# A memset between GpSimd's indirect transfers in a four-layer graph network kernel

## Chip, cores and metric

The kernel runs on one core of a Trainium2 chip. The metric is the device time of one execution in microseconds (us). It is given as the median of three executions; the profile is that of one of them.

## The reference

A graph of 6250 nodes with 128 features and 100000 edges, sorted by target node, goes through four layers. Each takes relu(layernorm(x)) and adds its result to x.

```
edge_index = jnp.stack([src, dst])
h = jnp.maximum(_layernorm(x, axis=-1), 0.0)
x = x + _L0_gnn_ref(h, edge_index, ...)      # two rounds of normalised neighbour sums, then two linear maps
h = jnp.maximum(_layernorm(x, axis=-1), 0.0)
x = x + _L1_gnn_ref(h, edge_index, edge_attr_128, ...)   # attention over edges, 8 heads, segment softmax
h = jnp.maximum(_layernorm(x, axis=-1), 0.0)
x = x + _L2_gnn_ref(h, edge_index, ...)      # two rounds of mean over neighbours with linear maps
h = jnp.maximum(_layernorm(x, axis=-1), 0.0)
x = x + _L3_gnn_ref(h, edge_index, ...)      # per edge a softmax over three gates, sum over edges
```

In attention an edge needs the key and value row of its source node, in the last layer the row of its source node with the logits of its gates. Both are gathers by `src` and sums by `dst`.

## The kernel before

Edges are cut into 782 tiles of 128. Three stages send indirect transfers from the queue of GpSimd (POOL), one for each tile, 128 rows each:

- **Scatter.** An adjacency matrix is kept in HBM (`d_adj`), in 52 blocks of rows. VectorE (DVE) counts pairs of equal keys, batch by batch (16 tiles a batch, `same_dve`), ScalarE (ACT) turns the counts into bfloat16 (`counts_act`), and POOL scatters the counts of each tile into `d_adj` (`scatter_pool`, L494). SP first fills `d_adj` with zeros. SP's queue reads the blocks back (`dense_sp`) once enough parts of four tiles have landed (`parts_landed`), and TensorE (PE) multiplies them with the node features (L819). This dense pass runs four times: twice in the first layer, twice in the third; only the first of them waits for the scatter.
- **Attention.** POOL gathers 1 KB rows of keys and values from `tab_kv` into `rows` (`att_pool`, L1289), 832 gathers in 208 parts of four. Four parts fit into the ring, so part n waits until DVE has used part n - 4 (`kv_done`). The parts fall into seven stretches; behind each, DVE works out running maxima before it goes on. PE multiplies, DVE scores, SP loads the edges' attributes and stores and loads the values. Behind the last gather follow a tail of sums and the end of the layer.
- **Gate pass.** POOL gathers rows of `tab_gate` (`gathers`, L376), again 832 in 208 parts with a ring of four parts (`gate_msg`). PE, ACT and DVE make gates and messages and sum them.

Each engine takes its instructions in order. On POOL's queue the order is: scatters of batches 0 to 12, fourteen gathers of edge rows (L2048), scatters of batches 13 to 48, the gathers of attention with one large memset behind the first four parts (L1292), the tail, the end of attention, the gathers of the gate pass, the end. `address` holds the scatter's targets and is not used after it; `small_flat` holds small values of other stages.

Two waits depend on a table in SBUF: ACT's on the zero fills (L640) and SP's on the landed parts (L768). Both load the value into a register with `value_load`; the other tables are read through the helper `registers` (L355).

Of the kernel before, what the change touches and what calls it, by code (L numbers as in the profile page):

```python
# [6 lines left out]
P = 128  # L7
# [5 lines left out]
TILES = -(-EDGES // P)  # L13
# [8 lines left out]
STEPS = TURNS * TURN  # L22
# [6 lines left out]
TILE_PARTS = -(-TILES // U)  # L29
# [9 lines left out]
BATCH_TILES = BATCH * U  # L39
# [6 lines left out]
ZERO_GROUPS = VBLOCKS // ZERO_GROUP  # L46
assert ZERO_GROUPS * ZERO_GROUP == VBLOCKS
FIRST_BATCHES = 13
TILE_CHUNKS = -(-TILES // P)
CHUNKS = -(-STEPS // P)  # L50
STEP_PAD = CHUNKS * P
# [32 lines left out]
def wait(engine, sem, value):  # L84

    if not (isinstance(value, int) and value <= 0):
        engine.wait_ge(sem, value)
# [53 lines left out]
def program(nc, a, out):  # L141
    F32, I32, BF16 = mybir.dt.float32, mybir.dt.int32, mybir.dt.bfloat16
    ALU, ACT, AX = mybir.AluOpType, mybir.ActivationFunctionType, mybir.AxisListType
    PE, DVE, SP, ACTIVATION = (mybir.EngineType.PE, mybir.EngineType.DVE, mybir.EngineType.SP,
                               mybir.EngineType.Activation)
    ds = bass.ds

    with ExitStack() as ctx:
# [9 lines left out]
        def part(buffer, at, shape, dtype=F32):  # L158

            size = int(np.prod(shape)) * (2 if dtype == BF16 else 4) // 4  # L160
            v = buffer[:, at:at + size]
            if dtype != F32:
                v = v.bitcast(dtype)
            if len(shape) > 1:
                names = "abc"[:len(shape)]
                v = v.rearrange(f"p ({' '.join(names)}) -> p {' '.join(names)}", **dict(zip(names[1:], shape[1:])))
            return v
# [33 lines left out]
        address = sb("address", [P, COLS], I32)  # L201
# [6 lines left out]
        parts_row = step_rows[V_ROW:V_ROW + 1, 3 * P:3 * P + VBLOCKS]  # L208
# [30 lines left out]
        small_flat = small[:].rearrange("p a b -> p (a b)")  # L239
# [52 lines left out]
        minus = part(acc_flat, weigh_at + 4 * P + COLS + 2 * BATCH_TILES, (BATCH_TILES,))  # L292
        counted_all = part(value_flat, 0, (COLS,))
        place_col = part(t_flat, 0, (COLS,), I32)
        key_rows = part(h_flat, 0, (2, BATCH_PAIRS, PAIR))
        same = part(hot_flat, 0, (BATCH_TILES, PAIR), BF16)
        v_tops = part(t_flat, COLS, (VBLOCKS,))
# [5 lines left out]
        zero_need_row = zero_need[0:1, :]  # L303
# [29 lines left out]
        def sem(name):  # L333
            if name not in sems:
                sems[name] = ctx.enter_context(nc.semaphore(name))
            return sems[name]
# [18 lines left out]
        def registers(engine_type, row, at, count, top):  # L355

            _, values = nc.values_load_multi_w_load_instructions(
                row[0:1, ds(at, count)], engines=[engine_type], min_val=0, max_val=top,
                skip_runtime_bounds_check_because="the tables are clamped when they are made")
            return values  # L360
# [7 lines left out]
        def gathers(pool, k, table, width, sources, free):  # L368

            for n in range(GATHER_TURNS[k] * PARTS):  # L370
                r = n % PARTS
                if n >= PARTS:
                    free(n - PARTS)
                for u in range(U):
                    at = n * U + u
                    pool.indirect_dma_start(rows[:, r * U + u, 0:width], None, table,  # L376
                                            bass.IndirectOffsetOnAxis(sources[:, at:at + 1], 0)).then_inc(rows_in[r], 16)

        def step_hot(free=lambda i, r: None):

# [103 lines left out]
        def scatter_pool(pool, first, last):  # L484

            for n in range(first * BATCH, last * BATCH):
                r = n % PARTS
                if n % BATCH == 0:
                    pool.wait_ge(sem("counts_ready"), n // BATCH + 1)
                if n >= PARTS:  # L490
                    pool.wait_ge(adj_out[r], 16 * U * (n // PARTS))
                    pool.sem_inc(sem("parts_landed"), 1)
                for tile in range(n * U, min((n + 1) * U, TILES)):
                    pool.indirect_dma_start(d_adj, bass.IndirectOffsetOnAxis(address[:, tile:tile + 1], 0),  # L494
                                            counts[:, tile:tile + 1], None).then_inc(adj_out[r], 16)

        def scatter_end(pool):

# [123 lines left out]
        def counts_act(act):  # L622

            def load(m, half):
                act.dma_start(key_rows[:, half].rearrange("p q e -> p (q e)"),
                              d_keys[ds(m * BATCH_PAIRS, BATCH_PAIRS), :].rearrange("q e -> (q e)").partition_broadcast(P)).then_inc(key_in[half], 16)
            act.wait_ge(sem("asked"), ASKED.index("pairs_ready") + 1)
            act.dma_start(d_keys.rearrange("(c p) e -> p c e", p=P), pair_count).then_inc(sem("keys_out"), 16)
            act.wait_ge(sem("keys_out"), 16)
            act.wait_ge(sem("asked"), ASKED.index("keys_ready") + 1)  # L630
            for m in range(2):
                load(m, m)
            act.wait_ge(sem("memory_set"), 4)
            act.wait_ge(sem("addresses"), 1)

            def batch(m, half, ahead=True, real=P):
                act.wait_ge(sem("targets_ready"), m + 1)
                if ahead:
                    load(m + 2, half)
                need = act.value_load(zero_need_row[0:1, ds(m, 1)], min_val=1, max_val=ZERO_GROUPS)  # L640
                act.wait_ge(sem("zeroed"), need)
                act.sem_inc(sem("turn"), 1)
                if real == P:
                    nc.scalar.activation(counts[:, ds(m * BATCH_TILES, BATCH_TILES)], counted(m), ACT.Copy).then_inc(sem("counts_ready"), 1)
                else:
                    first, tail = m * BATCH_TILES, TILES - 1 - m * BATCH_TILES
                    nc.scalar.activation(counts[:, first:TILES - 1], counted(m)[:, 0:tail], ACT.Copy)
                    nc.scalar.activation(counts[0:real, TILES - 1:TILES], counted(m)[0:real, tail:tail + 1], ACT.Copy).then_inc(sem("counts_ready"), 1)
            with act.Fori(0, (BATCHES - 3) // 2) as i:
                for s in range(2):  # L650
                    batch(i * 2 + s, s)
            batch(BATCHES - 3, 0)
            batch(BATCHES - 2, 1, False)
            batch(BATCHES - 1, 0, False, EDGES - (TILES - 1) * P)

# [107 lines left out]
        def dense_sp(sp, j):  # L763
            sp.wait_ge(sem("dense_open"), j + 1)
            for n in range(HALVES):
                v, hf, slot = n // 2, n % 2, n % 4
                if j == 0 and hf == 0:
                    parts = sp.value_load(parts_row[0:1, ds(v, 1)], min_val=1, max_val=TILE_PARTS)  # L768
                    sp.wait_ge(sem("parts_landed"), parts)
                wait(sp, sem("adj_used"), j * HALVES + n - 3)  # L770
                first = hf * HALF_BLOCKS[0] * P
                sp.dma_start(adj_half[slot].rearrange("p k f -> p (k f)"), adj[v][:, first:first + HALF_BLOCKS[hf] * P]).then_inc(adj_in[slot], 16)
# [504 lines left out]
        def weigh_dve(dve, of, turn, r):  # L1277
            at, wide = weighed(dve, of, turn, r)
            nc.vector.tensor_tensor(at, at, wide, ALU.mult).then_inc(sem("msg_weighed"), 1)

        def att_pool(pool):
            pool.wait_ge(sem("table_out"), KV_TABLE)
            pool.wait_ge(sem("g_out"), p_qkv.out0 + p_qkv.number(GROUPS, 0))
            for n in range(ALL_PARTS):
                r = n % PARTS
                if n >= PARTS:
                    pool.wait_ge(sem("kv_done"), n - PARTS + 1)
                for at in range(n * U, (n + 1) * U):
                    pool.indirect_dma_start(rows[:, r * U + at % U, 0:KV], None, tab_kv,  # L1289
                                            bass.IndirectOffsetOnAxis(src_col[:, at:at + 1], 0)).then_inc(rows_in[r], 16)  # L1290
                if n == PARTS - 1:
                    pool.memset(acc_flat[:], 0.0).then_inc(sem("sums_zeroed"), 1)  # L1292

# [719 lines left out]
        def _(pool):  # L2013
# [29 lines left out]

            scatter_pool(pool, 0, FIRST_BATCHES)
            pool.wait_ge(sem("step_tables"), 1)
            for c in range(CHUNKS):
                for k, tiles in enumerate((a["dst_tiles"], a["src_tiles"])):
                    pool.indirect_dma_start(edge_i[:, k * CHUNKS + c, :], None, tiles,  # L2048
                                            bass.IndirectOffsetOnAxis(step_i[:, 0, c:c + 1], 0)).then_inc(sem("step_rows"), 16)
            scatter_pool(pool, FIRST_BATCHES, BATCHES)  # L2050
            scatter_end(pool)
# [88 lines left out]
        def _(dve):  # L2140
# [21 lines left out]
            pairs_dve(dve, chain)  # L2162
            same_dve(dve, chain, 0, FIRST_BATCHES)

# [195 lines left out]
```

## Time and profile before

| | us |
|---|---|
| median of three executions | 5297.53 (5289.23 to 5300.6) |
| the profiled execution, own time | 5300.6 |
| its span, first to last instruction | 5298.2 |
| PE busy | 3810.5 (72%) |
| DVE busy | 3068.8 (58%) |
| POOL busy | 2681.8 (51%) |
| ACT busy | 1347.1 (25%) |
| mean granted TensorE clock | 0.817 |
| POOL's indirect transfers, L494, L1289, L376 | 782, 832, 832 |

How to read it: the shares of busy time are means over stages with different limits. The stages lie one behind the other, roughly scatter to 1130 us, rest of the first layer to 1690, attention to 2870, third layer to 4130, gate pass to 5235, end. "Issue" is time in which an engine waits for nothing that the profile shows. A wait is given as the idle time before an instruction, with what ended it.

### The profile page before, as it was taken

Reading aid. Unit: us, or ns where it says so; the run is one execution under the profiler, and the core shown is the slowest. Engines: PE = TensorE matmul, PEld = TensorE weight load, DVE = VectorE, ACT = ScalarE, POOL = GpSimd, SP = SyncE. Lnnn points to the kernel's source line nnn. Section 1 sums busy time; section 2 is a strip of 40 time slices with the busy share of each in tenths; the row PEclk is TensorE's granted clock in tenths of the full one; section 3 lists DMA queues with packets and bytes.
Section 4 is the critical chain, followed back from the end, with each engine's and each line's share of the span. In section 5 each row is a group of like instructions: output and inputs, shape, how many; then the busy total and the mean of one; then the engine's idle time right before and its main releaser. Section 6 shows DMA issues by size and latency. Waiting matters only on the chain.

```text
span 5298.2 us, 92124 instructions
## 1 busy us (share of the span) xinstructions
PE 3810.5 (72%) x23907; PEld 2946.1 (56%) x23908; DVE 3068.8 (58%) x9503; ACT 1347.1 (25%) x3578; POOL 2681.8 (51%) x2604
## 2 busy tenths in 40 slices
PE   1000299779997677787786649999998777777784
PEld 1000166446666666676675536666666766666674
DVE  7889621131115688999998761123114667666667
ACT  0002100010002244555554240001002233333333
POOL 7777777740001776777775320000000577777776
PEclk6555599989998988999998769999999766666655
DMA  9982165446564777887786115554554333333332
GB/s 371 370 280 88 34 188 170 146 134 193 190 192 125 210 221 220 242 243 227 224 260 194 43 55 190 192 192 144 193 189 130 101 101 104 101 102 101 100 104 77
DMA packets 537346, 892.87 MB, mean 169 GB/s; under 512 B 92522, under 2 KB 392140, under 8 KB 530910
## 3 DMA queue, kind: packets, MB, share of 16 engines
q1 hardware_dynamic: 420894, 611.37, 35.9%
q0 software_dynamic: 106912, 224.30, 15.9%
q10 hardware_dynamic: 9376, 55.32, 2.8%
q8 instruction: 65, 1.06, 0.1%
q14 instruction: 99, 0.81, 0.0%
HBM read 732.14 MB, written 158.57 MB: 168 GB/s over the span
## 4 chain that ended last, share of the span: by engine, by line
PE 39%; POOL 32%; issue 15%; DVE 7%; DMA 4%; ACT 2%; DVEq 1%; ACTq 0%; SPq 0%; POOLq 0%
PE ps L819 23%; POOL d_adj L494 12%; POOL work L376 11%; POOL work L1289 9%; DMA d_adj<-logits,address 3%; PE ps L1010 2%; PE ps L425 2%; PE ps L1811 2%; PE ps L1417 1%; PE ps L826 1%; PE ps L1404 1%; PE ps L1406 1%; POOL hw L2041 1%; PE ps L1800 1%; DVE acc L1461 1%
## 5 line engine op out<-in xcount | busy, mean ns | idle before, releaser
L376 POOL DMA_INDIRECT work<-tab_gate,src_col x832 | 833.3, 1002 | 1296.4 <-DMA tab_gate<-logits 1024.3
L1289 POOL DMA_INDIRECT work<-tab_kv,src_col x832 | 851.5, 1023 | 881.1 <-PE ps L1010 564.9
L819 PE MATMUL ps<-hw 128*128 128x384 bf16 x5096 | 862.8, 330 | 73.7 <-DVE hw L798 34.9
L494 POOL DMA_INDIRECT d_adj<-logits,address x782 | 795.1, 1017 | 238.3 <-issue 225.8
L819 PE MATMUL ps<-hw,work 128*128 128x384 bf16 x5096 | 849.5, 327 | 20.2 <-DMA work<-d_adj 20.2
L864 DVE TENSOR_TENSOR work<-work,ps 128x128 f32 (+1 forms) x208 | 59.8, 287 | 1354.4 <-ACT work L851 1347.2
L819 PEld LDWEIGHTS ps<-hw 128*128 128x128 bf16 x5096 | 501.9, 99 | 407.0 <-DMA hw<-d_adj 51.7
L819 PEld LDWEIGHTS ps<-hw,work 128*128 128x128 bf16 x5096 | 499.6, 98 | 342.7 <-issue 20.7
L851 ACT ACTIVATE work<-ps 128x128 f32 x208 | 57.8, 278 | 1749.1 <-PE ps L819 1749.1
L1811 PE MATMUL ps<-logits,work 128*128 x1664 | 321.0, 316 | 212.3 <-ACT work L1779 165.8
L1811 PEld LDWEIGHTS ps<-logits,work 128*128 128x128 f32 x1664 | 303.8, 274 | 288.5 <-issue 288.5
L425 PE MATMUL ps<-work 128*128 128x132 f32 x1664 | 369.9, 391 | 37.3 <-issue 33.3
L615 DVE SCALAR_TENSOR_TENSOR work<-hw,acc 128x256 bf16<-128x256 f32 x784 | 330.2, 487 | 48.5 <-DMA hw<-d_keys 41.5
L2106 PE MATMUL ps<-work 128*128 128x49 f32 x2 | 0.6, 415 | 492.0 <-DVE work L2204 492.0
L425 PEld LDWEIGHTS ps<-work 128*128 128x128 f32 x1664 | 323.0, 285 | 40.9 <-issue 40.5
L1784 ACT ACTIVATE work<-work 128x128 f32<-128x128 f32 x832 | 265.9, 390 | 226.4 <-DVE work L1841 226.4
L1417 PE MATMUL ps<-hw 128*128 128x136 f32 x1344 | 197.0, 290 | 120.8 <-DVE acc L1461 76.7
L2106 PEld LDWEIGHTS ps<-work 128*128 128x128 f32 x2 | 0.5, 309 | 492.3 <-issue 492.3
L1461 DVE TENSOR_TENSOR acc<-acc,ps 128x136 f32 x832 | 238.6, 287 | 24.1 <-DVE acc L1461 6.3
L1417 PEld LDWEIGHTS ps<-hw 128*128 128x128 f32 x1344 | 168.4, 191 | 147.0 <-issue 147.0
L1332 ACT ACTIVATE work<-ps 128x512 f32<-128x512 f32 x208 | 124.2, 597 | 474.5 <-PE ps L1393 451.8
L1404 PE MATMUL ps<-weights,work 128*128 128x128 f32 x1664 | 239.2, 289 | 5.4 <-issue 4.0
(419 smaller groups left out, 6354.1 us busy)
## 6 DMA issues: line engine op xcount, KB each, us to landing
hw<-d_adj SPq DMA_DIRECT2D x104, 800.0 KB
work<-d_adj SPq DMA_DIRECT2D x104, 800.0 KB
d_adj<-acc SPq DMA_DIRECT2D x52, 1568.0 KB, 21.6
hw<-d_adj SPq DMA_DIRECT2D x104, 768.0 KB
work<-d_adj SPq DMA_DIRECT2D x104, 768.0 KB
work<-attr_dram SPq DMA_DIRECT2D x832, 64.0 KB
d_value<-work SPq DMA_DIRECT2D x208, 256.0 KB
hw<-d_keys ACTq DMA_DIRECT2D x49, 1024.0 KB, 8.7
```

The source lines that it names most:

```text
L376: pool.indirect_dma_start(rows[:, r * U + u, 0:width], None, table, bass.IndirectOffsetOnAxis(sources[:, at:at + 1], 0)).then_inc(rows_in[ ...
L425: nc.tensor.matmul(self.place(r, u), hot[:, r * U + u, :], message(r, u), start=True, stop=True).then_inc(sem("win_done"), 1)
L494: pool.indirect_dma_start(d_adj, bass.IndirectOffsetOnAxis(address[:, tile:tile + 1], 0), counts[:, tile:tile + 1], None).then_inc(adj_out ...
L615: ins = nc.vector.scalar_tensor_tensor(same[:, k, :], key_rows[:, half, k // 2, :], key_col[:, at], weigh[:, k % 2, :], ALU.is_equal, ALU. ...
L819: last = nc.tensor.matmul(at, adj_half[2 * s + hf][:, k, :], xs[:, b, :], start=b == 0, stop=b == BLOCKS - 1)
L1289: pool.indirect_dma_start(rows[:, r * U + at % U, 0:KV], None, tab_kv, bass.IndirectOffsetOnAxis(src_col[:, at:at + 1], 0)).then_inc(rows_ ...
L1332: nc.scalar.activation(attr_t[:, r % RING2], banks(0), ACT.Copy).then_inc(sem("att_copied"), 1)
L1404: nc.tensor.matmul(e[:, u * D:(u + 1) * D], attr_t[:, r % RING2, u * D:(u + 1) * D], weight("L1_We"), start=True, stop=True)
L1417: nc.tensor.matmul(sum_place(6, u), hot_sum[:, r * U + u, :], msg_att[:, r * U + u, :], start=True, stop=True).then_inc(sem("win_done"), 1)
L1461: nc.vector.tensor_tensor(nodes, nodes, place, ALU.add).then_inc(sem("win_added"), 1)
L1784: last = nc.scalar.activation(scaled[:, u, :], rows[:, r * U + u, D:KV], ACT.Copy, scale=msg_gate[:, r * U + u, GATE2:GATE2 + 1])
L1811: last = nc.tensor.matmul(banks(2 + r % RING2)[:, u * 4:u * 4 + 4], hot_t[:, r % RING2, u * P:(u + 1) * P], logits_dst[:, ds(blocks[u], 1) ...
```

## The change

Behind each indirect transfer of the three stages POOL now executes a memset of 256 elements in all partitions: in the scatter from tile 288 on, into `early_pause` (bfloat16, in `small_flat`), in the two gathering stages into `pause` (int32, in `address`). Each increments the new semaphore `paced`, and before each POOL waits until the memset before it is complete. The memset stands behind the transfer, so a transfer's own wait is where it was. The two register loads on ACT and SP go through `registers`, which skips the check of the value's bounds and has 0 as its lower bound.

```
+SPREAD_FROM = 18 * BATCH_TILES
+SPREAD = TILES - SPREAD_FROM
...
+        pause = address[:, 0:2 * P]
+        early_pause = part(small_flat, 0, (2 * P,), BF16)
...
                     pool.indirect_dma_start(rows[:, r * U + u, 0:width], None, table,
                                             bass.IndirectOffsetOnAxis(sources[:, at:at + 1], 0)).then_inc(rows_in[r], 16)
+                    pool.wait_ge(sem("paced"), SPREAD + ATT_FILLS + at)
+                    pool.memset(pause, 0).then_inc(sem("paced"), 1)
...
                     pool.indirect_dma_start(d_adj, bass.IndirectOffsetOnAxis(address[:, tile:tile + 1], 0),
                                             counts[:, tile:tile + 1], None).then_inc(adj_out[r], 16)
+                    if tile >= SPREAD_FROM:
+                        wait(pool, sem("paced"), tile - SPREAD_FROM)
+                        pool.memset(early_pause, 0.0).then_inc(sem("paced"), 1)
...
-                need = act.value_load(zero_need_row[0:1, ds(m, 1)], min_val=1, max_val=ZERO_GROUPS)
+                need, = registers(ACTIVATION, zero_need_row, m, 1, ZERO_GROUPS)
...
-                    parts = sp.value_load(parts_row[0:1, ds(v, 1)], min_val=1, max_val=TILE_PARTS)
+                    parts, = registers(SP, parts_row, v, 1, TILE_PARTS)
...
+        ATT_FILLS = STEPS
+
...
                     pool.indirect_dma_start(rows[:, r * U + at % U, 0:KV], None, tab_kv,
                                             bass.IndirectOffsetOnAxis(src_col[:, at:at + 1], 0)).then_inc(rows_in[r], 16)
+                    pool.wait_ge(sem("paced"), SPREAD + at)
+                    pool.memset(pause, 0).then_inc(sem("paced"), 1)
```

`BATCH_TILES` is 16, `TILES` 782, `STEPS` 832, `P` 128, so `SPREAD` is 494.

## Rows read from the trace of the kernel before

**Rows 1.** The page: its chain by line, and the costliest groups on POOL.

```profile
PE ps L819 23%; POOL d_adj L494 12%; POOL work L376 11%; POOL work L1289 9%; DMA d_adj<-logits,address 3%; PE ps L1010 2%; PE ps L425 2%; PE ps L1811 2%; PE ps L1417 1%; PE ps L826 1%; PE ps L1404 1%; PE ps L1406 1%; POOL hw L2041 1%; PE ps L1800 1%; DVE acc L1461 1%
...
L376 POOL DMA_INDIRECT work<-tab_gate,src_col x832 | 833.3, 1002 | 1296.4 <-DMA tab_gate<-logits 1024.3
...
L1289 POOL DMA_INDIRECT work<-tab_kv,src_col x832 | 851.5, 1023 | 881.1 <-PE ps L1010 564.9
...
L494 POOL DMA_INDIRECT d_adj<-logits,address x782 | 795.1, 1017 | 238.3 <-issue 225.8
```

**Rows 2.** The chain by line, from 470 to 1130, 1720 to 2870 and 4160 to 5240.

```profile
by line: POOL d_adj L494 60.9%; issue 24.6%; DMA d_adj<-logits,address 14.3%; DMA hw<-d_adj 2.3%; POOLq L492 0.1%; SPq L772 0.0%
...
by line: POOL work L1289 38.9%; issue 20.5%; PE ps L1417 6.9%; PE ps L1404 5.0%; PE ps L1406 4.7%; DMA work<-tab_kv,src_col 3.2%; PE ps L1391 3.2%; PE ps L1393 2.3%; DVE acc L1461 1.8%; DVE hw L1622 1.2%; DVE hw L1625 1.2%; DVE hw L1644 1.2
...
by line: POOL work L376 51.6%; issue 18.5%; PE ps L425 9.6%; PE ps L1811 9.1%; PE ps L1800 4.2%; ACT work L1779 3.0%; DVE work L1849 0.6%; DMA work<-tab_gate,src_col 0.6%; DVE hw L448 0.5%; DVEq L357 0.3%; DVE small L1831 0.3%; DVE small L1
```

**Rows 3.** POOL's waits: for whom, us in total, times, longest.

```profile
POOL work L376 <- issue: 248.9, 817, 0.3
...
POOL work L1289 <- DVE hw L1501: 71.0, 26, 13.1
...
POOL work L376 <- DVE work L1849: 23.1, 14, 14.6
```

**Rows 4.** Attention and gate pass: length, busy us of PE, PEld, DVE, ACT, POOL.

```profile
1724.00:2868.00 1144.00, 857.76 (x6403) 770.49 (x6403) 993.59 (x2097) 551.97 (x1436) 832.55 (x816) 0.93 0.78 228
...
4164.00:5235.00 1071.00, 825.79 (x4100) 739.62 (x4100) 753.94 (x3064) 418.14 (x1229) 817.76 (x816) 0.63 0.37 101
```

**Rows 5.** POOL in order of time, around its large memset: start, us, [idle before].

```profile
1717.13 0.95 POOL L1289 DMA_INDIRECT work<-tab_kv,src_col  x1 [0.31 <-issue]
1718.08 5.67 POOL L1292 MEMSET acc<- 128x6664 f32 x1
1723.91 0.95 POOL L1289 DMA_INDIRECT work<-tab_kv,src_col  x1 [0.16 <-issue]
...
1729.33 0.95 POOL L1289 DMA_INDIRECT work<-tab_kv,src_col  x1 [0.30 <-issue]
```

**Rows 6.** POOL's memsets by form: count, busy us and mean ns of one.

```profile
L1292 POOL MEMSET acc<- 128x6664 f32 x1 | 5.7, 5667 | 0.0
...
L2032 POOL MEMSET work<- 128x128 f32 x1 | 0.2, 204 | 0.0
```

**Rows 7.** POOL at the start, in order of time.

```profile
1.34 0.85 POOL L2016 MEMSET acc<- 128x896 bf16 x1
2.12 0.43 POOL L2017 MEMSET logits<- 128x392 f32 x1
```

**Rows 8.** The last scatter on POOL, and PE behind it.

```profile
1129.31 0.97 POOL L494 DMA_INDIRECT d_adj<-logits,address  x1 [0.31 <-issue]
...
1144.80 6.44 PE L819 MATMUL ps<-hw 128*128 128x384 bf16 x24 [6.74 <-DMA hw<-d_adj]
```

**Rows 9.** POOL's long waits: three of attention's six, and the gate pass.

```profile
1897.48 1.14 POOL L1289 DMA_INDIRECT work<-tab_kv,src_col  x1 [5.54 <-DVE hw L1501]
...
2078.88 1.35 POOL L1289 DMA_INDIRECT work<-tab_kv,src_col  x1 [13.06 <-DVE hw L1501]
...
2805.16 1.35 POOL L1289 DMA_INDIRECT work<-tab_kv,src_col  x1 [10.59 <-DVE hw L1501]
...
4164.18 0.94 POOL L376 DMA_INDIRECT work<-tab_gate,src_col  x1 [14.62 <-DVE work L1849]
4165.43 0.95 POOL L376 DMA_INDIRECT work<-tab_gate,src_col  x1 [0.30 <-issue]
```

**Rows 10.** The gate gathers' line: duration of one, ns, minimum, median, maximum.

```profile
L376 POOL DMA_INDIRECT work<-tab_gate,src_col x832: 940/947/1465, 4129.4 to 5233.6; - x167
```

**Rows 11.** One long scatter issue, and DVE beside it.

```profile
630.45 6.69 DVE L2241 TENSOR_TENSOR x<-x,biases 128x6272 f32<-128x6272 f32 x1
630.76 7.22 POOL L494 DMA_INDIRECT d_adj<-logits,address  x1 [0.30 <-issue]
```

## The prediction

> **What bounds the kernel now.** I read the page first: the chain that ended last gives 12, 11 and 9% of the span to the three lines where POOL issues an indirect transfer (L494, L376, L1289) and 15% to "issue" [rows 1]. Those three lines are where the change works, so I then read the chain again for each of their stages: of the scatter stage 60.9% is L494 and 24.6% issue, of the attention stage 38.9% and 20.5%, of the gate stage 51.6% and 18.5% [rows 2]. The reader should see that "issue" belongs to POOL here: the table of POOL's waits shows 226 to 249 us of it in each of the three stages, in steps of at most 0.3 us before nearly every one of the 2446 transfers, and beside it only 71.0 us of waiting for DVE in attention, 23.1 us in the gate pass and almost nothing in the scatter [rows 1, 3]. POOL sends one transfer per 1.25 us or little more (0.94 to 0.97 busy, then 0.30) from the first to the last, and takes no breath. PE, at 826 of 1071 us in the gate pass, and DVE, at 994 of 1144 us in attention, are close behind but not in front [rows 4].
>
> **What the change adds.** A memset of 256 elements behind each scatter from tile 288 on (782 - 288 = 494), behind each of the 832 gathers of attention and each of the 832 of the gate pass: 2158 memsets, all on the queue that sets the pace. Each waits first for the memset before it. That one lies in front of a whole transfer issue of 0.94 us or more, so it has long been done when the wait is reached. A wait that is already met costs POOL nothing visible: the first of every four gathers has such a wait in front of it already, and the 0.30 us before it (1729.33, the fifth behind the long memset) is that of every other [rows 5]. So the wait is 0, and so is what stands behind it on POOL, the next transfer, apart from the memset's own time.
>
> **The price of one memset.** The trace has no short memset between two transfers, but it has a long one: L1292, 6664 elements, in the middle of the gathers [rows 5]. The transfer before it starts at 1717.13, the one behind it at 1723.91, 6.78 us later, where two neighbours without a memset are 1.25 apart (4164.18 and 4165.43 [rows 9]). So it added 5.53 us. POOL's memsets of 6664 and of 128 elements take 5667 and 204 ns [rows 6]: a line of (5667 - 204) / 6536 = 0.836 ns an element and 0.10 us fixed. 6664 elements at 0.836 are 5.57 us, so the memset added its elements and nothing fixed (5.53 - 5.57 = -0.04). For 256 elements, whichever type: 0.214 - 0.04 = 0.17 us. Upper end of the same kind: memsets that follow each other start at the spacing of their elements plus 0.03 (896 elements: 2.12 - 1.34 = 0.78 us [rows 7]), which for 256 gives 0.25 us. I take 0.19, near the row that stands in the same place, and keep 0.17 and 0.25.
>
> Laid end to end by their recorded times, 0.31 for the memset and 0.30 for the gap, the same rows would give 0.31 a memset, and 2158 of them 669 us. The Trainium skill (Perfetto Trace Analysis, GPSIMD Engine Instruction) says a GpSimd instruction's recorded span is unreliable and that one should go by the spacing of starts. The trace agrees: spans laid end to end would give L1292 5.67 us, its spacing gives 5.53.
>
> **Scatter.** 494 x 0.19 = 94 us. POOL waits for nothing here, and nothing behind it has slack: and PE has caught up: the last scatter starts at 1129.31, and PE then stands for 6.74 us before it can take the half block that needed it, at 1144.80 [rows 8]. The first dense pass ends with POOL, so all 94 count. SP's queue waits for POOL too (L769) and will wait 94 us longer; behind it are only the reads of the blocks that PE waits for anyway.
>
> **Attention.** 832 x 0.19 = 158 us, less what POOL gives back of its own waits. Six of these, one at the end of each stretch, make up 61 us (the first 5.54, the second 13.06, the last and the three like it 10.6 to 10.9 [rows 9]): DVE is busy with the stretch's maximum and POOL has filled its four parts of the ring. A slower POOL fills them later: 16 issues x 0.19 = 3 us at each, 18 in all, and the small ones (10 us) go altogether; if POOL also enters the stall with less of a lead, up to all 71 go. Between 27 and 71 I take 40: 118 us. DVE's 994 us of work fit the longer stage.
>
> **Gate pass.** The first sixteen memsets only shorten the 14.62 us wait at its start [rows 9]. 816 x 0.19 = 155, less the other 8.5 us of waits: 147 us.
>
> **The loads of registers** (L640, L768): 49 on ACT, 52 on SP, by another call. ACT's are ahead of waits, in a stage that POOL paces. SP's precede a wait for POOL. I put them at 0; were this cover gone, a dozen register instructions on an engine that is not in the chain are still far below 0.2%. DVE, PE and the transfers' sizes are untouched.
>
> **Sum.** 94 + 118 + 147 = 359 us on the profiled execution's own 5300.6 us, of which the span is 5298.2. That execution is 3.1 us above the median of the three runs, 5297.5, so the forecast is 5657 us. With 0.17: 84 + 70 + 130 = 284, 5582 us. With 0.25: 124 + 181 + 196 = 501, 5799 us. That is the forecast's own range, with the give-back at 71 for the low end and at 27 for the high one.
>
> **Rivals.**
>
> *Mostly hidden.* The 0.30 us between two issues may be time in which POOL stands idle, and a short memset may fall into it. For it: 0.31 fits 0.30 nearly. Against it: behind L1292 there are still 0.16 us to the next issue, and it took back only 0.04 of its length [rows 5]. Wholly hidden, nothing happens: 5298 us, no change. Half hidden (0.10 a memset): 49 + about 50 + 73, some 5470 us.
>
> *Faster.* Issues take 0.94 us at best and 1.00 to 1.02 on average, so 833.3 - 832 x 0.94 = 51 us in the gate pass, 851.5 - 832 x 0.94 = 69 in attention and (795.1 - 782 x 0.97) x 494 / 782 = 23 in the paced scatter lie above the shortest [rows 1, 8, 10]. If back-to-back issues get in their own way (descriptors that wait for room), a pause would give these back. If the memset is hidden besides, the time is 5298 - 143 = 5155 us; it decides as soon as a memset costs under 143 / 2158 = 0.07 us net. Against it: after POOL had stood still for 14.62 us, the next issue took 0.94 and the one after came 1.25 later, as ever [rows 9], so a pause buys nothing; and the long issues lie beside long DVE work (7.22 us beside a DVE addition of 6.69 us [rows 11]), not beside short spacing.
>
> *Dearer.* If POOL's gap comes in full on both sides, a memset costs 0.31 (669 less about 55 given back: 5911 us) up to 0.31 + 0.16 = 0.47 us (1014 - 55: 6257 us). For it: such a row as L494's 7.22 us shows that POOL can be held for as long as DVE works, and a memset could be held in the same way. The Trainium skill (SBUF — State Buffer, Who interferes with whom) narrows this: a DVE instruction with two SBUF inputs holds off only a GpSimd instruction that reads SBUF, and a memset reads nothing. The addition of rows 11 has two SBUF inputs beside an issue that reads its indices, which agrees; no row here shows a memset beside one.
>
> **Chances.** Forecast (0.16 to 0.25 us a memset) 0.62; dearer 0.13; partly hidden, with a loss still above 0.2%, 0.10; wholly hidden 0.07; faster 0.08. A run can tell 0.2%, about 11 us, from no change. Slower: 0.62 + 0.13 + 0.10 = 0.85; same 0.07; faster 0.08. For eight in ten the range goes from the forecast's own 5582 to 5799 down into the partly hidden case and up into the dearer one: 5440 to 5920 us.
>
> **What would show it.** POOL's issue spacing in the paced stages should be about 1.44 us (1.25 + 0.19), issues themselves still 0.94 to 0.97; the last scatter should start near 1223 instead of 1129, attention's gathers should take about 1290 instead of 1173 us, the gate's about 1250 instead of 1104. The six waits of attention should shrink to some 7 to 10 us, the small ones vanish. PE's granted clock and DVE's work per part should not change. I am wrong if the spacing stays at 1.25 to 1.30 (the gap was free), if issues get shorter than 0.94 (the pause pays), or if the memset's start lies well behind the end of the issue before it (a wait that I called met was not).

## The result and the profile after

The changed kernel takes 5644.8 us (median of four, 5637.41 to 5651.16) against 5297.7 for the kernel before (median of four). The ratio is 1.0656, with a 95% interval of 1.0642 to 1.0672: 347 us slower, where 359 were forecast. The span of its profiled execution is 5646.7 us. Each experiment below is compared with the kernel before as it ran beside it.

The page of the changed kernel: its chain that ended last, by engine and by line, and the costliest groups on POOL. Its lines L380, L1300 and L500 are L376, L1289 and L494 of before [rows 1].

```profile
POOL 51%; PE 29%; issue 10%; DVE 6%; DMA 3%; ACT 1%; DVEq 0%; POOLq 0%; ACTq 0%; SPq 0%
PE ps L828 22%; POOL work L380 14%; POOL d_adj L500 13%; POOL work L1300 12%; POOL address L383 5%; POOL address L1303 4%; POOL small L504 3%; PE ps L1019 2%; DMA d_adj<-logits,address 1%; PE ps L835 1%; POOL hw L2054 1%; DMA work<-tab_kv,src_col 1%; DVE acc L1474 1%; PE ps L1465 1%; PE ps L1009 1%
...
L380 POOL DMA_INDIRECT work<-tab_gate,src_col x832 | 799.9, 961 | 1169.2 <-DMA tab_gate<-logits 1024.2
L1300 POOL DMA_INDIRECT work<-tab_kv,src_col x832 | 857.4, 1031 | 741.6 <-PE ps L1019 571.4
...
L500 POOL DMA_INDIRECT d_adj<-logits,address x782 | 803.4, 1027 | 171.9 <-issue 166.4
...
L1303 POOL MEMSET address<- 128x256 int32 x832 | 274.4, 330 | 0.4
L383 POOL MEMSET address<- 128x256 int32 x832 | 274.3, 330 | 0.4
```

POOL's share of the chain is 51%, and "issue" is 10% where it was 15. The memsets L383, L1303 and L504 stand in the chain themselves, with 5, 4 and 3%. An issue of the gate pass has become shorter on average, 961 ns for 1002; those of attention and of the scatter have not.

POOL's waits in the changed kernel, in us, with times and the longest, as in rows 3:

```profile
POOL work L380 <- issue: 133.7, 830, 0.3
...
POOL work L1300 <- DVE hw L1514: 40.0, 17, 8.5
...
POOL work L380 <- DVE work L1862: 11.3, 1, 11.3
```

POOL still waits for DVE in attention, 40.0 us instead of 71.0. "Issue" is half of what it was per transfer, since the gap behind a memset is 0.16 instead of 0.30 us. Three rows of POOL in the gate pass, in order of time, answer to rows 5:

```profile
4801.40 0.95 POOL L380 DMA_INDIRECT work<-tab_gate,src_col  x1 [0.16 <-issue]
4802.34 0.34 POOL L383 MEMSET address<- 128x256 int32 x1
4802.84 0.95 POOL L380 DMA_INDIRECT work<-tab_gate,src_col  x1 [0.16 <-issue]
```

From one issue to the next it is 1.44 us, and 1.25 of before plus the 0.19 of the forecast are 1.44. The memset starts when the issue before it ends. The median spacing over all issues of a stage is 1.44 in attention, 1.44 in the gate pass and 1.47 in the paced scatter, where it was 1.25, 1.25 and 1.27.

Attention and gate pass as two stretches, as in rows 4 (the columns behind the five engines are the granted clock, the DMA share and GB/s):

```profile
1826.00:3109.00 1283.00, 909.03 (x6472) 832.57 (x6471) 1003.91 (x2110) 553.87 (x1440) 1114.52 (x1637) 0.88 0.70 205
4403.00:5584.00 1181.00, 896.81 (x4116) 800.43 (x4116) 751.50 (x3075) 429.12 (x1234) 1049.45 (x1631) 0.59 0.34 92
```

POOL is busy for 1049 of 1181 us of the gate pass where it was 818 of 1071. The granted clock has fallen from 0.93 to 0.88 and from 0.63 to 0.59, and PE's busy time has risen with it, from 826 to 897 us in the gate pass. PE still has a quarter of the stage free.

Where the 348.5 us between the two spans lie, by the first and the last issue of each stage in the two traces:

| stretch | before | after | difference | forecast |
|---|---|---|---|---|
| start to the last scatter | 1129.3 | 1232.3 | +103.0 | 94 |
| last scatter to attention's first gather | 565.9 | 572.6 | +6.7 | 0 |
| attention, first to last gather | 1172.4 | 1304.2 | +131.8 | 118 |
| to the gate pass's first gather | 1261.9 | 1258.8 | -3.1 | 0 |
| gate pass, first to last gather | 1104.2 | 1215.7 | +111.5 | 147 |
| to the end | 64.6 | 63.1 | -1.5 | 0 |

The total is nearer than its terms, and that is luck: two terms that were too small, 30 us together with the way behind the scatter, stand against one that was 36 us too large. The experiments ask first whether the price of a memset is what the forecast took it for, and then what made the gate pass cheaper.

### The profile page after: what moved, and what is told of

It is laid out like the page before. It is cut to its first block, busy times and chain, and to the rows that moved or that the text cites. A ratio compares the mean times of both kernels' runs of the same rounds, so it can differ in the third digit from the quotient of the medians.

```text
span 5646.7 us, 94080 instructions
## 1 busy us (share of the span) xinstructions
PE 3944.3 (70%) x23907; PEld 3061.6 (54%) x23908; DVE 3064.8 (54%) x9503; ACT 1355.6 (24%) x3578; POOL 3366.4 (60%) x4762
## 4 chain that ended last, share of the span: by engine, by line
POOL 51%; PE 29%; issue 10%; DVE 6%; DMA 3%; ACT 1%; DVEq 0%; POOLq 0%; ACTq 0%; SPq 0%
PE ps L828 22%; POOL work L380 14%; POOL d_adj L500 13%; POOL work L1300 12%; POOL address L383 5%; POOL address L1303 4%; POOL small L504 3%; PE ps L1019 2%; DMA d_adj<-logits,address 1%; PE ps L835 1%; POOL hw L2054 1%; DMA work<-tab_kv,src_col 1%; DVE acc L1474 1%; PE ps L1465 1%; PE ps L1009 1%
## 5 line engine op out<-in xcount | busy, mean ns | idle before, releaser
L380 POOL DMA_INDIRECT work<-tab_gate,src_col x832 | 799.9, 961 | 1169.2 <-DMA tab_gate<-logits 1024.2
L1300 POOL DMA_INDIRECT work<-tab_kv,src_col x832 | 857.4, 1031 | 741.6 <-PE ps L1019 571.4
L828 PE MATMUL ps<-hw,work 128*128 128x384 bf16 x5096 | 866.8, 331 | 76.9 <-DMA work<-d_adj 75.9
L500 POOL DMA_INDIRECT d_adj<-logits,address x782 | 803.4, 1027 | 171.9 <-issue 166.4
L1824 PE MATMUL ps<-logits,work 128*128 x1664 | 339.7, 327 | 212.3 <-ACT work L1792 212.3
L1824 PEld LDWEIGHTS ps<-logits,work 128*128 128x128 f32 x1664 | 322.5, 289 | 293.9 <-issue 293.9
L431 PE MATMUL ps<-work 128*128 128x132 f32 x1664 | 391.8, 408 | 79.6 <-issue 70.0
L431 PEld LDWEIGHTS ps<-work 128*128 128x128 f32 x1664 | 337.5, 297 | 88.6 <-issue 86.5
L1502 DVE TENSOR_TENSOR work<-ps,work 128x512 f32<-128x512 f32 x208 | 143.8, 691 | 243.6 <-DMA work<-tab_kv,src_col 167.0
L1303 POOL MEMSET address<- 128x256 int32 x832 | 274.4, 330 | 0.4
L383 POOL MEMSET address<- 128x256 int32 x832 | 274.3, 330 | 0.4
L2119 PEld LDWEIGHTS ps<-work 128*128 128x128 f32 x2 | 0.5, 310 | 496.2 <-issue 496.2
```

The lines of the kernel that those rows point to most:

```text
L383: pool.memset(pause, 0).then_inc(sem("paced"), 1)
L431: nc.tensor.matmul(self.place(r, u), hot[:, r * U + u, :], message(r, u), start=True, stop=True).then_inc(sem("win_done"), 1)
L828: last = nc.tensor.matmul(at, adj_half[2 * s + hf][:, k, :], xs[:, b, :], start=b == 0, stop=b == BLOCKS - 1)
L1303: pool.memset(pause, 0).then_inc(sem("paced"), 1)
L1824: last = nc.tensor.matmul(banks(2 + r % RING2)[:, u * 4:u * 4 + 4], hot_t[:, r % RING2, u * P:(u + 1) * P], logits_dst[:, ds(blocks[u], 1) ...
```

## Experiments

Those that have memsets are built on the changed kernel with the two register loads of before.

**1. The memsets without the loads.**

```
-                need, = registers(ACTIVATION, zero_need_row, m, 1, ZERO_GROUPS)
+                need = act.value_load(zero_need_row[0:1, ds(m, 1)], min_val=1, max_val=ZERO_GROUPS)
...
-                    parts, = registers(SP, parts_row, v, 1, TILE_PARTS)
+                    parts = sp.value_load(parts_row[0:1, ds(v, 1)], min_val=1, max_val=TILE_PARTS)
```

> The changed kernel with its two register loads put back to those of the kernel before, so only the 2158 memsets and their waits are left. If the memsets are the whole change, this takes what the changed kernel takes, 5645 us within 8. If the loads carried a part, this lies off by that part: for each 0.1 us that a load on SP or ACT had saved or cost on the path, 5 us (52 loads).

Measured: 5648.2 us (5633.33 to 5658.68), before 5288.7, ratio 1.0675 (1.0653 to 1.0696), an interval that overlaps the change's own. The loads carry nothing that these runs can tell from zero. The loads alone were not tried.

**2 to 4. The price of one memset.** Only the length changes: no memset but its wait and its increment, one element, and 512 elements in the two gathering stages.

```
-                    pool.memset(pause, 0).then_inc(sem("paced"), 1)
+                    pool.sem_inc(sem("paced"), 1)
```

> As the run before, but each memset is replaced by an increment of the same semaphore on POOL: the waits stay, the work of 256 elements goes. My theory is that a wait already met costs nothing and only the elements cost: 5298 us, at most 15 more. The rival, that the second instruction and its wait stretch POOL's dispatch, gives part of the 0.19 us back at each of 2158 places: with half of it, about 5470 us.

Measured: 5293.8 us, before 5288.7, ratio 1.0002 (0.9988 to 1.0016), and the spacing stays at 1.25 us. A wait that is already met and an increment cost nothing that these runs can tell from zero.

```
-        pause = address[:, 0:2 * P]
-        early_pause = part(small_flat, 0, (2 * P,), BF16)
+        pause = address[:, 0:1]
+        early_pause = part(small_flat, 0, (2 * P,), BF16)[:, 0:1]
```

> The memsets are there, each with its wait, but of one element instead of 256. If a memset costs its elements alone (0.83 ns each, nothing fixed), the spacing of issues stays at 1.25 us and the time is 5298, at most 30 us more (0.02 us a memset). If a memset has a fixed price between two transfers (0.10 us, the constant of the recorded spans), it is 1.35 us and some 5298 + 216 - 60 = 5450 us. In the gate pass the phase theory (an issue whose start falls into a DVE instruction with two SBUF inputs is held until that ends) expects issues as long as before, 833 us in all, since the spacing is that of before.

Measured: 5309.0 us, ratio 1.0035 (1.0022 to 1.0049). POOL in the gate pass, by group (busy us, mean ns, idle before) and in order of time:

```profile
L380 POOL DMA_INDIRECT work<-tab_gate,src_col x832 | 834.2, 1003 | 1197.6 <-DMA tab_gate<-logits 1019.0 <-issue 159.0 <-DVE work L1862 19.6
...
L383 POOL MEMSET address<- 128x1 int32 x832 | 97.7, 117 | 0.2
```

```profile
4500.40 0.95 POOL L380 DMA_INDIRECT work<-tab_gate,src_col  x1 [0.19 <-issue]
4501.34 0.12 POOL L383 MEMSET address<- 128x1 int32 x1
4501.65 0.95 POOL L380 DMA_INDIRECT work<-tab_gate,src_col  x1 [0.19 <-issue]
```

The memset is recorded with 117 ns, but the spacing is 1.25 us as without it: the gap of 0.30 is now 0.12 of memset and 0.19 of gap. So the gap did take up a memset's fixed part. 13 of the 20 us that are left lie at the scatter's end: five until the last scatter, and eight between it and attention's first gather, where PE has one block more to do (below). The gate pass's issues are as long as before, 1003 ns.

```
-        pause = address[:, 0:2 * P]
+        pause = address[:, 0:4 * P]
```

> 512 elements instead of 256 in attention and the gate pass, the scatter's as in the change. Elements alone: 0.41 us a memset, spacing 1.65 us; attention 832 x 0.41 less 71 given back = 270, gate pass 832 x 0.41 less 23 and up to 50 = 270 to 318, scatter 110: 5950 to 6000 us. If the first 0.3 us had been hidden in POOL's gap, the step from 256 to 512 would cost more than the step from 0 to 256, over 0.25 us an issue: above 6050 us.

Measured: 5958.8 us, ratio 1.1271 (1.1250 to 1.1291). The same two views of its gate pass:

```profile
L380 POOL DMA_INDIRECT work<-tab_gate,src_col x832 | 794.0, 954 | 1158.7 <-DMA tab_gate<-logits 1019.1 <-issue 133.4 <-DVE work L1862 6.2
L383 POOL MEMSET address<- 128x512 int32 x832 | 451.0, 542 | 0.3
```

```profile
5000.67 0.95 POOL L380 DMA_INDIRECT work<-tab_gate,src_col  x1 [0.16 <-issue]
5001.62 0.54 POOL L383 MEMSET address<- 128x512 int32 x1
5002.32 0.95 POOL L380 DMA_INDIRECT work<-tab_gate,src_col  x1 [0.16 <-issue]
```

The spacing is 1.65. For 1, 256 and 512 elements it is 1.25, 1.44 and 1.65 us: 0.19 for the first 256 and 0.21 for the second. Straight through the last two it is 0.82 ns an element, and by this line, an estimate, the first 25 or so elements are free. Nothing like a hidden 0.3 us is there, which disposes of the rival *mostly hidden*, and a price of 0.31 an issue, as laying recorded spans end to end would have given, is not there either.

**5 to 7. Why the gate pass's issues became shorter.** The steady state of the gate pass before the change, POOL and DVE in order of time (two of a part's four gathers; other engines left out):

```profile
4501.72 0.69 DVE L383 TENSOR_TENSOR work<-iota,rels 128x512 f32<-128x512 f32 x1
4501.77 1.46 POOL L376 DMA_INDIRECT work<-tab_gate,src_col  x1 [0.30 <-issue]
...
4503.53 0.94 POOL L376 DMA_INDIRECT work<-tab_gate,src_col  x1 [0.30 <-issue]
```

The issue at 4501.77 starts 0.05 us behind DVE's comparison (L383) and takes 1.46 instead of 0.95 us: it ends 0.82 us behind the end of the comparison at 4502.41. Counted over the trace of before, 167 of the 832 issues start while this instruction runs (the expectation below has 169), and together they are 36.9 us longer than 0.95 each. Not all of them are held. One part earlier the issue comes 0.03 us behind the comparison's start:

```profile
4496.65 0.75 DVE L383 TENSOR_TENSOR work<-iota,rels 128x512 f32<-128x512 f32 x1
4496.68 0.94 POOL L376 DMA_INDIRECT work<-tab_gate,src_col  x1 [0.30 <-issue]
```

Here the issue keeps its 0.94 us and the comparison takes 0.75 instead of 0.69. In the gate pass of before, no issue that starts up to 0.043 us behind the comparison is longer, and the 63 comparisons beside these take 0.758 us in the median. From 0.046 us on, the comparison keeps its 0.693 us and the issue is held, unless it starts in the last 0.15 us of the comparison: the 88 issues that take over 1.0 us all end 0.81 to 0.82 us behind the comparison's end, wherever in it they started, and their excess is the whole of the 36.9 us. Whoever comes first by these few hundredths goes on, and the other waits.

The comparison reads two tensors from SBUF (`iota`, `rels`). DVE's work on a part waits for gathers to land (L1826, in 125 of the 208 parts), and these come at POOL's pace, so its place between two issues is nearly the same in part after part, right at this edge: the collision repeats itself, 88 times in 208 parts. The changed kernel in the same place:

```profile
4800.62 0.69 DVE L389 TENSOR_TENSOR work<-iota,rels 128x512 f32<-128x512 f32 x1
4800.91 0.33 POOL L383 MEMSET address<- 128x256 int32 x1
4801.40 0.95 POOL L380 DMA_INDIRECT work<-tab_gate,src_col  x1 [0.16 <-issue]
```

A part lasts 4 x 1.44 = 5.76 us now, where it was 4 x 1.25 and, in a part with a hold, 0.51, and the comparison meets the memset, not an issue. In the whole gate pass 3 issues start in it (0.6 us) and 200 memsets, all of which take 0.33 to 0.34 us. The row of the memset's line gives minimum, median and maximum in ns:

```profile
L383 POOL MEMSET address<- x832: 325/327/338, 4369.3 to 5584.5; 128x256 int32 x167
```

So a memset is not held, an issue is. This bears out what the Trainium skill (SBUF — State Buffer, Who interferes with whom) says: a DVE instruction with two SBUF inputs contends with a GpSimd instruction that reads SBUF, not with one that only writes it; an issue reads its row numbers from there. The same section tells of a probe in which `tensor_tensor` did not stall transfers; for these indirect ones, beside a comparison with both inputs in SBUF, the rows say otherwise, and the measurement decides. Three runs test it.

```
-                nc.vector.tensor_tensor(hot[:, r * U:(r + 1) * U, :], iota[:].unsqueeze(1)...
+                nc.vector.tensor_tensor(hot[:, r * U:(r + 1) * U, :], (iota[:] if numbers is None else numbers).unsqueeze(1)...
...
+            numbers = banks(1)[:, 0:P]
+            chain.after(nc.vector.tensor_copy(numbers, iota[:]))
             gate_sums.start(dve)
```

> The kernel before, without any memset on POOL; in the gate pass alone DVE's comparison that makes the hot rows reads its row of numbers from a PSUM bank that is free there, not from SBUF, so it has one SBUF input instead of two. Theory of the hold: an issue of POOL that starts while DVE runs an instruction with two SBUF inputs is held; in the kernel before 169 of the gate pass's 832 issues start in this comparison, and they are 36.9 us longer together. So the issues' sum falls from 834 to about 798 us and the time by 30 to 37 us, to some 5255. Rival, that issues behind one another get in their own way and only a pause helps: nothing changes, 5289.

Measured: 5262.3 us (5247.62 to 5267.47), before 5287.9, ratio 0.9949 (0.9937 to 0.9962): 26 us faster, without any memset. The issues' sum fell by the 36 us that were expected; the time fell by less than the 30 to 37. In the two traces the gate pass, first to last gather, is 35 us shorter. Its line on the page, and one pair of rows in order of time:

```profile
L376 POOL DMA_INDIRECT work<-tab_gate,src_col x832 | 796.9, 958 | 1297.4 <-DMA tab_gate<-logits 1024.3
```

```profile
4509.58 0.69 DVE L383 TENSOR_TENSOR work<-ps,rels 128x512 f32<-128x512 f32 x1
4509.94 0.95 POOL L376 DMA_INDIRECT work<-tab_gate,src_col  x1 [0.30 <-issue]
```

The issue starts 0.36 us behind the comparison's start, inside it, and takes 0.95. Of the 155 issues that start in the comparison in this run, 104 of them more than 0.05 us behind its start, none is longer. The same work at the same place, with one of its two inputs in PSUM, holds nothing.

The same edit on the kernel with memsets:

> The memsets with the same comparison from PSUM in the gate pass. There only 4 issues started in the comparison, at a cost of 0.6 us, so the theory of the hold expects no more than 5 us: about 5645 as the memsets alone, and the gate pass's issues at about 797 us. If the comparison from PSUM had been quicker or slower for a reason of its own, that would show here as it does in the run before.

Measured: 5641.3 us (before 5287.9, ratio 1.0670, 1.0655 to 1.0686), and the gate pass's issues sum to 800 us, as without the edit. Nothing is left there to gain.

```
+            def delay(i, r):
+                wait(dve, sem("delayed"), i * PARTS + r)
+                nc.vector.memset(address[:, 0:128], 0).then_inc(sem("delayed"), 1)
-            edge_loop(dve, [(2, logits), (3, message), (2, gates), (0, step_hot(hot_free)), ...
+            edge_loop(dve, [(2, logits), (3, message), (2, gates), (0, delay), (0, step_hot(hot_free)), ...
```

> The kernel before with a memset of 128 elements on DVE (not on POOL) ahead of the comparison in the gate pass, which moves the comparison by some 0.1 to 0.2 us and leaves its inputs in SBUF. In the steady state of before it starts 0.05 us ahead of an issue and holds it. Moved behind the issue's start it should leave most issues alone: issues' sum at about 800 to 815 us, time 5260 to 5275. If the issue is read later than at its start, the hold stays and the time is 5289. The rival of back-to-back issues expects 5289 as well.

Measured: 5265.5 us (5263.36 to 5267.99), ratio 0.9962 (0.9948 to 0.9977). DVE has more to do than before and the kernel is 22 us faster. Its line, and DVE and POOL in order of time:

```profile
L376 POOL DMA_INDIRECT work<-tab_gate,src_col x832 | 806.2, 969 | 1293.0 <-DMA tab_gate<-logits 1024.1
```

```profile
4504.62 0.17 DVE L1864 MEMSET address<- 128x128 int32 x1
...
4504.70 0.95 POOL L376 DMA_INDIRECT work<-tab_gate,src_col  x1 [0.30 <-issue]
4504.79 0.69 DVE L383 TENSOR_TENSOR work<-iota,rels 128x512 f32<-128x512 f32 x1
...
4505.95 0.95 POOL L376 DMA_INDIRECT work<-tab_gate,src_col  x1 [0.30 <-issue]
```

The comparison now starts 0.09 us behind the issue's start, not 0.05 ahead of it, and the issue takes 0.95. 58 issues still start in it, 9.9 us longer together: a shift of phase takes most of the cost, not all. The pace of the issues is that of before, so it was no pause on POOL that made them shorter.

**8 to 10. One stage at a time.** The memsets of the other two stages are left out, as in the run with those of the gate pass alone:

```
-                        wait(pool, sem("paced"), tile - SPREAD_FROM)
-                        pool.memset(early_pause, 0.0).then_inc(sem("paced"), 1)
...
-                    pool.wait_ge(sem("paced"), SPREAD + at)
-                    pool.memset(pause, 0).then_inc(sem("paced"), 1)
...
-                    pool.wait_ge(sem("paced"), SPREAD + ATT_FILLS + at)
+                    pool.wait_ge(sem("paced"), at)
```

> Memsets only behind the gate pass's 832 gathers. Terms that do not touch each other: 832 x 0.19 = 158, less 10 of waits and 37 of shorter issues = 111 us on 5289: 5400 us, with scatter and attention as before. If the shorter issues had come from anything earlier in the kernel, the gate pass alone would cost up to 147: 5436.

Measured: 5404.8 us, before 5287.9, ratio 1.0227 (1.0212 to 1.0241): 117 us. The gate pass's first to last gather takes 1215.3 us and its issues sum to 800 us, both as in the full change, so they become shorter by the stage's own memsets.

> Memsets only behind attention's 832 gathers. By the sum of terms: 832 x 0.19 = 158, less some 30 that POOL gives back of its waits for DVE at the stretches' ends: 128 to 131 us on 5288, 5418 us, scatter and gate pass as before. If the give-back needed the scatter's memsets too, or a part of attention's loss belonged to other stages, it would not be that.

Measured: 5417.3 us, before 5291.6, ratio 1.0239 (1.0222 to 1.0256): 126 us.

> Memsets only behind the last 494 scatters. 494 x 0.19 = 94 us; in the trace of the changed kernel the scatter took 103 us longer, and the way from the last scatter to the first gather of attention 7 us more (PE has one whole block more to do behind its last wait). So 5288 + 94 = 5382 if the surplus was chance, 5288 + 110 = 5398 if it belongs to the memsets.

Measured: 5408.3 us, before 5291.6, ratio 1.0214 (1.0197 to 1.0231): 117 us, 104 to 122 by the interval. In this run POOL also waits at the end of the scatter for its last memset. The last scatter is 104 us later in its trace, and attention begins 14 us further behind it. 117 + 126 + 117 = 360 us, and all three together took 359.5 (experiment 1): within the 8 or 9 us of each interval, the stages do not touch each other.

The surplus behind the last scatter can be seen on PE, in order of time. Before, one whole block follows the half block of 1144.80 [rows 8]:

```profile
1151.52 8.13 PE L819 MATMUL ps<-hw,work 128*128 128x384 bf16 x49
```

In the changed kernel:

```profile
1247.61 6.08 PE L828 MATMUL ps<-hw,work 128*128 128x384 bf16 x24 [5.44 <-DMA work<-d_adj]
...
1253.97 8.13 PE L828 MATMUL ps<-hw 128*128 128x384 bf16 x49
...
1262.38 8.13 PE L828 MATMUL ps<-hw,work 128*128 128x384 bf16 x49
```

Behind its last wait for a half block PE has two whole blocks to do instead of one. The surplus comes in steps of a block, 8.4 us, and it also came with one element, where the last scatter was only 5 us late. Why the last blocks come so close together was not followed further.

**11. Holds in attention.** There no PSUM bank is free, so ACT makes the hot rows. The run has no memsets, and its gate pass is that of experiment 5.

```
+            def make_hot(n, r):
+                for u in range(U):
+                    last = nc.scalar.activation(hot[:, r * U + u, :], iota[:], ACT.Abs, bias=rel_col[:, ds(n * U + u, 1)], scale=-1.0)
...
+                nc.scalar.activation(rows_r, rows_r, ACT.Relu, bias=1.0, scale=-1.0).then_inc(sem("hot_ready"), 1)
```

> No memsets on POOL; the gate pass with its comparison from PSUM (5262 us). In attention ACT now makes the hot rows, four instructions and one more for each part, two parts ahead, and DVE's comparison with two SBUF inputs (0.69 us, 208 times) is gone. Theory of the hold: the 21 us by which issues that start in that comparison are longer go away, and DVE, with 143 us less to do, catches up sooner behind each stretch, so that some of POOL's 71 us of waits go too: 5200 to 5245 us. Rival: ACT, at 552 of 1144 us, gets some 350 us more, its copies for PE come later and take the pace over: 5262 or more. The memset plays no part in this one; it asks whether the issues' holds in attention are worth as much as those in the gate pass.

Measured: 5246.9 us (5244.53 to 5265.51), before 5291.6, ratio 0.9926 (0.9906 to 0.9947), the fastest of all runs and better than both kernels; its interval and that of experiment 5 (0.9937 to 0.9962) overlap, so the times alone do not show a gain over that run. It lies 2 us above the 5200 to 5245 that were expected. In the traces, attention's issues sum to 819 us instead of 852, but POOL waits longer for DVE, as its row shows beside the 71.0 of rows 3, and the stage gains 13 us:

```profile
POOL work L1289 <- DVE hw L1518: 89.5, 22, 18.7
```

## Why the prediction came out as it did

**What bounds the kernel:** right. Every stage moved by what was put on POOL's queue, the stages add up, and the chain now runs over the memsets.

**Price of a memset, 0.19 us:** right. The long memset in the same place gave "its elements and nothing fixed", and 1, 256 and 512 elements bear that out. The row itself gave 0.17; that the choice between 0.17 and 0.25 fell on the very 0.19 was luck, no row gave it. The 0.25 of memsets that follow each other would have been too high by 0.06 for 2158 of them.

**The wait costs nothing, the loads cost nothing:** both within the noise, of experiment 2 and of experiment 1.

**Scatter, 94 us:** too small, 117 measured alone (104 to 122), 110 in the changed kernel's trace. The step that failed is that nothing but the memsets' own time would be added. Of the 103 us to the last scatter, 494 spacings that grew by 0.195 make up 96 and four gaps of 0.9 us another 3; the rest lies in longer issues and ahead of the first memset. The other 7 us lie behind the last scatter, where SP was to have only reads left that PE waits for anyway: PE had a block more to do behind its last wait.

**Attention, 118 us:** 126 alone, 132 in the trace. The mis-sized term is what POOL gives back of its waits, taken as 40; it gave 31 (71.0 to 40.0). The lower bound of 27, from 3 us at each stretch's end and the small waits, was the better estimate. The issues also grew by 6 us in sum, for which the forecast had no term.

**Gate pass, 147 us:** 117 alone, 111 in the trace, the term whose mechanism was missed. The rival *faster* held that the 51 us above the shortest issue might come back, and I set it aside with "a pause buys nothing", reading one issue behind a pause. I also wrote that long issues lie beside DVE work, and did not ask which DVE work the gate pass's long issues lie beside: 37 of those 51 us belong to issues beside one and the same instruction, in nearly the same phase. A pause of 0.19 us an issue moves that phase, and the issues' sum fell from 833 to 800 us. The reason that the rival gave, issues that get in each other's way, was not the cause: experiments 5 and 7 gave the time back at the old pace. Had I counted it, the forecast for the gate pass would have been 158 - 10 - up to 37.

**Dearer:** false. No memset was held; the longest of all 2158 took 0.35 us.

**Signs:** spacing, issues and the last scatter's start came as named (1.44, 0.95 to 0.97, 1232 for 1223), the small waits for DVE are nearly gone, and the six long ones are 3.8 to 8.5 us, most of them 6.3, where 7 to 10 were named. That PE's granted clock would not change was wrong (0.93 to 0.88, 0.63 to 0.59); it cost nothing that the stages show, since POOL stays in front of PE.

## What to carry to other kernels

Where POOL's indirect transfers set the pace, a memset that is put between them costs its elements nearly in full, and the price can be read from any long instruction that already stands there, by the spacing of starts. Where two engines run in step, look for a duration that is longer by the same amount in part after part and for the instruction of the other engine beside it: such a collision repeats itself, and moving it by a tenth of a microsecond, or taking one of the two operands from PSUM, gives most of it back, here for nothing.

## What the runs showed of the hardware

- An indirect transfer of 128 rows occupies POOL for 1.25 us from start to start in the gathers and 1.27 in the scatter. A memset of one element behind it is free, and from 256 to 512 elements one costs 0.82 ns (int32). By a straight line through these, an estimate, about 25 are free. 256 elements added 0.19 us as int32 and 0.195 as bfloat16, recorded with 0.33 us both.
- In the gate pass of before, an issue that starts 0.046 us or more behind the start of the comparison with two SBUF inputs (0.69 us) ends no sooner than 0.81 us behind its end: it is held by 0.5 us at most. One that starts up to 0.043 us behind it is not held, and the comparison takes 0.06 us more. With one of the inputs in PSUM, 155 starts in it cost the issues nothing. 200 memsets that started in the same instruction were not held.
- In the scatter of the changed kernel, POOL stood for 0.88 to 0.90 us instead of 0.16 at four places 153.6 us apart; with memsets of one element it stood for 1.17 to 1.29 us at three places 134 us apart. The cause is open.
